# Weight chunks requested by GpSimd on its own queue, with a reordered head, middle and end, in a float32 kernel of 16 images

**Profile.** One profiled execution on the slowest core, in us unless ns is written; L12 is line 12 of the kernel. 1 busy time (PEld: TensorE's weight loads), 2 busy tenths in 40 slices (PEclk: granted clock), 3 DMA queues, 4 the chain that ended last, 5 costly groups with the idle time before them and its releaser, 6 DMA issues.

```text
span 2400.2 us, 26315 instructions
## 1 busy us (share of the span) xinstructions
PE 2292.6 (96%) x9876; PEld 1823.3 (76%) x9876; DVE 1856.8 (77%) x2208; ACT 1371.5 (57%) x1480; POOL 107.1 (4%) x108
## 2 busy tenths in 40 slices
PE   5879999999999999999999999999999999999995
PEld 4668787777877777777887778777787777877784
DVE  7888678787787878786878768787678787787755
ACT  4667535764367724776356753577535774377721
POOL 0000000000000000000000000000000000000000
PEclk8989999999999999999999999999999999999998
DMA  6687757657577657765587465956757766577642
GB/s 233 217 296 247 261 182 294 232 205 278 173 264 252 245 196 260 249 247 200 195 302 257 176 217 196 343 195 217 266 186 286 242 224 250 205 268 262 221 147 105
DMA packets 175086, 557.55 MB, mean 232 GB/s; under 512 B 32496, under 2 KB 40944, under 8 KB 141680
## 3 DMA queue, kind: packets, MB, share of 16 engines
q1 hardware_dynamic: 149808, 508.65, 59.1%
q10 hardware_dynamic: 25152, 47.21, 5.5%
HBM read 483.94 MB, written 71.74 MB: 232 GB/s over the span
## 4 chain that ended last, share of the span: by engine, by line
PE 47%; issue 32%; DVE 9%; DMA 6%; ACT 3%; POOL 2%; SPq 0%; ACTq 0%; POOLq 0%; DVEq 0%
PE products L657 16%; PE products L659 15%; PE products L660 15%; DMA xs<-in_x 3%; DMA bc<-r_dram 2%; DVE grp L1058 2%; POOL scal L966 1%; PE small L571 1%; DMA r_dram<-scal 1%; DVE grp L1072 1%; DVE a_lo L998 1%; DVE ystat L1081 1%; DVE grp L1024 1%; ACT grp L704 1%; ACT a_hi L727 1%
## 5 line engine op out<-in xcount | busy, mean ns | idle before, releaser
L657 PE MATMUL products<-a_hi,wr 128*128 128x512 f32 x3168 | 1254.8, 396 | 40.2 <-DVE grp L1033 20.2
L659 PE MATMUL products<-a_hi,wr 128*128 128x512 f32 x3168 | 1238.4, 391 | 0.0
L660 PE MATMUL products<-a_lo,wr 128*128 128x512 f32 x3168 | 1237.0, 390 | 0.0
L657 PEld LDWEIGHTS products<-a_hi,wr 128*128 128x128 f32 x3168 | 597.9, 189 | 227.5 <-issue 95.8
L998 DVE TENSOR_TENSOR a_lo<-grp,a_hi 128x1536 fp32r<-128x1536 f32 x288 | 505.3, 1754 | 317.3 <-ACT a_hi L727 310.0
L727 ACT ACTIVATE a_hi<-grp 128x1536 fp32r<-128x1536 f32 x288 | 426.8, 1484 | 512.0 <-DVE grp L1024 278.0
L660 PEld LDWEIGHTS products<-a_lo,wr 128*128 128x128 f32 x3168 | 597.4, 189 | 126.4
L659 PEld LDWEIGHTS products<-a_hi,wr 128*128 128x128 f32 x3168 | 597.9, 189 | 118.5
L743 ACT ACTIVATE grp<-grp,vec 128x512 f32<-128x512 f32 x384 | 284.2, 804 | 191.7 <-DVE grp L1058 191.6
L1058 DVE TENSOR_TENSOR grp<-grp,bc 128x1536 f32<-128x1536 f32 x128 | 220.9, 1751 | 70.6 <-DMA bc<-r_dram 70.5
L704 ACT ACTIVATE grp<-products,vec 128x512 f32<-128x512 f32 x384 | 235.0, 679 | 2.3 <-PE products L660 2.0
(11 more groups left out here) (100 smaller groups left out, 564.3 us busy)
## 6 DMA issues: line engine op xcount, KB each, us to landing
wr<-w_dram SPq DMA_DIRECT2D x249, 1152.0 KB, 8.7
grp<-in_x SPq DMA_DIRECT2D x64, 768.0 KB, 12.9
grp<-in_x SPq DMA_DIRECT2D x32, 1536.0 KB, 13.4
out<-grp ACTq DMA_DIRECT2D x60, 768.0 KB, 7.4
xs<-in_x SPq DMA_DIRECT2D x42, 512.0 KB, 8.5
bc<-r_dram SPq DMA_DIRECT2D x64, 256.0 KB, 5.1
xs<-in_L_conv_W SPq DMA_DIRECT2D x35, 384.0 KB, 14.5
sq<-in_L_conv_W SPq DMA_DIRECT2D x32, 384.0 KB, 12.7
```

Of the source, the lines that this page charges most:

```text
L657: nc.tensor.matmul(acc, hi, a_hi[:, a, c, :], start=(fresh and c == 0), stop=False, skip_group_check=True)
L659: nc.tensor.matmul(acc, lo, a_hi[:, a, c, :], start=False, stop=False, skip_group_check=True)
L660: mm = nc.tensor.matmul(acc, hi, a_lo[:, a, c, :], start=False, stop=(c == HALF - 1), skip_group_check=True)
```

**Old kernel.**

| | before |
|---|---|
| median of 3 runs | 2399.71 us |
| the profiled execution | 2401.93 us |
| its span | 2400.2 us |
| PE busy | 2292.6 us (96%) |
| DVE busy | 1856.8 us (77%) |
| ACT busy | 1371.5 us (57%) |
| POOL busy | 107.1 us (4%), 108 instructions |
| mean granted clock of TensorE | 0.985 |
| weight chunks requested by SP | 249 of 1152.0 KB, 8.7 us to landing |
| queue of SP's DMA (q1) | 508.65 MB, 59.1% of the 16 engines' span |

**Computes.**

```python
def _L0_conv_ref(x, W1, b1, g1, beta1, W2, b2, g2, beta2, W3, b3):
    h = jnp.transpose(x, (0, 2, 3, 1))
    h = jnp.einsum('bhwc,oc->bhwo', h, W1) + b1
    h = jax.nn.gelu(_layernorm(h, g1, beta1), approximate=False)
    h = jnp.einsum('bhwc,oc->bhwo', h, W2) + b2
    h = jax.nn.gelu(_layernorm(h, g2, beta2), approximate=False)
    h = jnp.einsum('bhwc,oc->bhwo', h, W3) + b3
    return jnp.transpose(h, (0, 3, 1, 2))

def _L1_conv_ref(x, W, b):
    x_se = x.mean(axis=(2, 3))
    x_se = jnp.einsum('bc,oc->bo', x_se, W) + b
    return x * hardsigmoid(x_se)[:, :, None, None]

x = x + _L0_conv_ref(_gn(x), W1, b1, g1, beta1, W2, b2, g2, beta2, W3, b3)
x = x + _L1_conv_ref(_gn(x), W, b)
```

**Modification.** For pairs two to eight the chunk requests move from SP's program to GpSimd's, on semaphores of their own, at the same steps; GpSimd's reciprocal roots are now placed at steps 3 and 4 of the job, behind that step's request. In the first pair SP still requests. Besides: the excitation of the odd image is spread over steps 3, 4, 6 and 7 of role 1 and step 2 of role 2; the normalisations 1 and 2 go behind the addition of step 6 in roles 1 and 2 after the first pair, and `low(n + 1, 0)` ahead of normalisation 3; x planes are requested and taken at other steps; W2's halves 2 and 3 are transposed at plane 2 instead of 0; in the head the statistics of x go ahead of W1's sums; at the end ScalarE copies the mean into SBUF, and four channels' blocks are scaled by VectorE and two by ScalarE, each stored by one DMA, from two queues.

```diff
 def loads_of_slot(i):
...
-    return sum(1 for c in range(FAST, i + 1) if c % W_SLOTS == i % W_SLOTS)
+    return sum(1 for c in range(FAST if i < 32 else 32, i + 1) if c % W_SLOTS == i % W_SLOTS)
...
 W2_PIECES = ["W11", "W12", "W22", "S1", "S3", "S2", "S4"]
-W2_TURN = {(0, 7, 1): (0, 1), (1, 1, 0): (2, 3), (1, 3, 2): (4, 5), (1, 4, 1): (6, 7), (1, 5, 1): (8, 9),
+W2_TURN = {(0, 7, 1): (0, 1), (1, 1, 2): (2, 3), (1, 3, 2): (4, 5), (1, 4, 1): (6, 7), (1, 5, 1): (8, 9),
            (1, 6, 2): (10, 11)}
...
 STAGES = 4
+END_DVE = 4
 N_W2 = 3 * FAST
...
-XS_LOAD = {(4, 8): (0,), (5, 1): (1,), (5, 4): (2,), (5, 5): (3,), (5, 7): (4, 5)}
+XS_LOAD = {(4, 8): (0,), (5, 1): (1,), (5, 3): (2,), (5, 4): (3,), (5, 6): (4,), (5, 7): (5,)}
...
...
...
...
                             if i == 2 * FAST + 2:
                                 pieces = store_pieces(pieces, N_W2)
-                            if i >= FAST:
+                            if FAST <= i < 32:
                                 load_chunk(i)
-                    elif (r, k) == (4, 1):
-                        load_chunk(32 * q + 31)
-                    elif r == 5 and k >= 6 and nxt:
-                        load_chunk(32 * (q + 1) + k - 6)
+                    elif (n, k) == (4, 1):
+                        load_chunk(31)
                     if (r, k) == (3, 5):
...
-            for o in range(T):
-                if o < HALF:
-                    sp.wait_ge(out_ready, T * (B - 1) + o + 1)
-                else:
-                    sp.wait_ge(out2_ready, o - HALF + 1)
-                for tile in range(TILES):
-                    sp.dma_start(out_v[B - 1, :, o:o + 1, tile * TOK:(tile + 1) * TOK],
-                                 grp[:, place(PAIRS - 1, "Yb"), tile, o:o + 1, :]).then_inc(end_stored, 16)
+            for o in range(END_DVE):
+                sp.wait_ge(out_ready, T * (B - 1) + o + 1)
+                sp.dma_start(out_v[B - 1, :, o, :].rearrange("p (a n) -> p a n", a=TILES),
+                             grp[:, place(PAIRS - 1, "Yb"), :, o, :]).then_inc(end_stored, 16)
             wait_stored(sp, B - 1)
-            sp.wait_ge(end_stored, 16 * T * TILES)
+            sp.wait_ge(end_stored, 16 * T)
...
                 else:
-                    pe.wait_ge(w_loaded[i % W_SLOTS], 16 * loads_of_slot(i))
+                    pe.wait_ge((w_loaded if i < 32 else v_loaded)[i % W_SLOTS], 16 * loads_of_slot(i))
                 pe.wait_ge(op_ready, m + 1)
...
                 mm.then_inc(wt_ready, 1)
+            gx_sum(0, 0)
+            gx_sum(0, 1)
             for m in range(2):
...
                 nc.tensor.matmul(small[:, 0:1], ones[:], wmean[:, 8 + m:9 + m], start=True, stop=True).then_inc(b_made, 1)
-            gx_sum(0, 0)
-            gx_sum(0, 1)
             for n in range(JOBS):
                 for k in range(1, steps(n) + 1):
...
-            def excite(im, half):
+            def excite(im, first, end):
                 g = place(im // 2, "Yb" if im % 2 else "Ya")
                 act.wait_ge(gate_ready, im + 1)
-                for o in range(HALF * half, HALF * (half + 1)):
+                for o in range(first, end):
                     t = grp[:, g, :, o, :]
...
                         .then_inc(out_ready, 1)
-                act.wait_ge(out_ready, T * im + HALF * (half + 1))
+                if end % HALF:
+                    return
+                half = end // HALF - 1
+                act.wait_ge(out_ready, T * im + end)
                 for tile in range(TILES):
...
                         if r == 2 and q > 0:
-                            excite(2 * q - 1, 1)
+                            excite(2 * q - 1, 5, 6)
                     if k == 3:
                         if late:
...
                         if r == 1 and q > 0:
-                            excite(2 * q - 1, 0)
+                            excite(2 * q - 1, 0, 2)
                     if k == 4:
...
                         if r == 0 and q > 0:
                             prep(2 * q + 1, 0)
+                        if r == 1 and q > 0:
+                            excite(2 * q - 1, 2, 3)
                     if k == 5:
...
                         if r == 0 and q > 0:
                             prep(2 * q + 1, 3)
+                        if r == 1 and q > 0:
+                            excite(2 * q - 1, 3, 4)
                     if k == 7:
                         if n == 0:
...
                         if n == 0:
                             prep(1, 3)
+                        if r == 1 and q > 0:
+                            excite(2 * q - 1, 4, 5)
                     weights(n, k)
...
                     if r == 5 and k == 6:
-                        excite(2 * q, 0)
+                        excite(2 * q, 0, 3)
                     if k == 7 and (r == 4 or nxt):
...
                     if r == 5 and k == 7:
-                        excite(2 * q, 1)
+                        excite(2 * q, 3, 6)
...
             for n, v in enumerate((b1, b2, b3, g1, g2, beta1, beta2, Lb)):
                 act.dma_start(vec[:, n, :], v.rearrange("(p t) -> p t", p=P)).then_inc(vec_loaded, 16)
-            for tc in range(HALF + 1):
+            for tc in range(T):
                 take_row(tc)
             high_w1(0)
-            for tc in range(HALF + 1, T):
-                take_row(tc)
-            high_w1(1)
             prep(0, 0)
             high(0, 0)
+            high_w1(1)
             high(0, 1)
             for n in range(JOBS):
...
                     job_plain(n)
+            act.wait_ge(mean_made, 1)
+            act.wait_ge(xstat_ready, 12 * B)
+            nc.scalar.activation(xs[:, 0:C].rearrange("p (j t) -> p t j", t=T),
+                                 products[:].rearrange("p a b -> p (a b)")[:, 0:C].rearrange("p (t j) -> p t j", t=T),
+                                 ACT.Copy).then_inc(mean_copied, 1)
             act.wait_ge(gate_ready, B)
-            for o in range(HALF, T):
+            for o in range(END_DVE, T):
                 t = grp[:, place(PAIRS - 1, "Yb"), :, o, :]
...
                     .then_inc(out2_ready, 1)
+                act.wait_ge(out2_ready, o - END_DVE + 1)
+                act.dma_start(out_v[B - 1, :, o, :].rearrange("p (a n) -> p a n", a=TILES), t).then_inc(end_stored, 16)
...
+            def load_chunk(i):
+                j = i % 32
+                pool.wait_ge(p_done, chunk_end(i - W_SLOTS))
+                pool.dma_start(wr[:, i % W_SLOTS].bitcast(F32), w_dram[j // 14, j % 7] if j < 28 else w3_dram[j - 28]) \
+                    .then_inc(v_loaded[i % W_SLOTS], 16)
             def x_rstd(im):
...
             for n in range(JOBS):
                 q, r = n // 6, role(n)
-                if n > 0 and fast(n - 1):
-                    ln_rstd(n - 1, 0)
-                    ln_rstd(n - 1, 1)
-                if r == 5:
-                    y_rstd(2 * q)
-                    if q + 1 < PAIRS:
-                        x_rstd(2 * q + 2)
-                if r == 0 and q > 0:
-                    x_rstd(2 * q + 1)
-                    y_rstd(2 * q - 1)
-                if n == 0:
-                    x_rstd(1)
+                nxt = q + 1 < PAIRS
+                for k in range(1, steps(n) + 1):
+                    if fast(n) and n >= 6:
+                        load_chunk(chunk_at(n, k) + LEAD)
+                    elif (r, k) == (4, 1) and q > 0:
+                        load_chunk(32 * q + 31)
+                    elif r == 5 and k >= 6 and nxt:
+                        load_chunk(32 * (q + 1) + k - 6)
+                    if n > 0 and fast(n - 1) and k in (3, 4):
+                        ln_rstd(n - 1, k - 3)
+                    if r == 5 and k == 3:
+                        y_rstd(2 * q)
+                        if nxt:
+                            x_rstd(2 * q + 2)
+                    if r == 0 and q > 0 and k == 3:
+                        x_rstd(2 * q + 1)
+                        y_rstd(2 * q - 1)
+                    if n == 0 and k == FAST:
+                        x_rstd(1)
             y_rstd(B - 1)
...
                 low(n, 2)
+                t_sum(n, 3)
                 s_sum1(2, "S3", "W11", "W21", ALU.subtract)
...
                     if k == 5:
                         low(n, 6)
-                        if late:
+                        if late and (r == 3 or n <= W3_JOB):
                             normalise(n - 1, 1)
...
                     if k == 6:
                         add(n, 1)
+                        if r in (1, 2) and n > W3_JOB:
+                            normalise(n - 1, 1)
+                            normalise(n - 1, 2)
+                        low(n + 1, 0)
                         if late:
                             normalise(n - 1, 3)
-                        low(n + 1, 0)
                         if r == 0:
...
                         else:
+                            if nxt:
+                                x_stats(q, 2)
```

(44 more changed lines are left out.)

**Estimate beforehand.** The prediction took TensorE, busy for 96% of the span, to bound the kernel. Gains of 12 us inside the pairs, 5 in the head and 3 at the end made 20 us, so 2380 us, range 2364 to 2396.

**Effect.** The kernel now needs 3.8% more time.

The changed kernel took 2489.60 us (median of 4 runs, 2485.07 to 2499.22) against 2399.22 us before. The ratio is 1.038, with a 95% interval of 1.0348 to 1.0413: 90 us slower, where 20 us faster was forecast. The profiled execution took 2499.22 us, 10 us more than the median, so its waits may stand somewhat high beside those of the other kernels. Its mean granted clock was 0.967, against 0.985 before.

The account below looks back on a forecast made before the run.

Parts of the forecast that it names:

- The frame: Whole kernel: TensorE bounds it, busy 96% of the span; only gaps inside the pairs and the head and end can change.
- the new order of that work: Inside pairs two to eight: moved normalisations and excitations gain 1.5 to 2 us per pair, 12 us over seven.
- the weights' own queue: Weight requests of pairs two to eight: brings little, as TensorE waited 6.4 us for weights; a 1 us request costs nothing.
- Normalisations behind the addition: Pairs two to eight, 14 places: two normalisations on VectorE go behind the addition they delay; part of the 12 us gain.
- The additions' wait of 20.2 us: Inside the pairs: TensorE waited 15 times for the addition at L1033, late because two normalisations stand ahead on VectorE.
- Excitations spread over role 1: Role 2, step 2: ScalarE spends 3.49 us on three excitations ahead of the second variance; two of three move away.
- the way to a slower time that I named: All seven pairs: GpSimd's requests take over 2 us each, powers, normalisations and products come late, 2412 us; slower 0.09.
- Head: Before and around the first product at 37.89 us: about 2 us from VectorE's work moved, 3 us from later half turns.
- the later half turns: Head: they relieve TensorE's 9.9 us wait at L598 by 3 us.
- End: Last six sums: 1 us each from SBUF instead of 1.49, minus a 1 us copy; with wider stores 3 us in all.

**Why the prediction was wrong.**

The frame held: TensorE is the limit, head and end are small, and inside a pair the time is set by how long TensorE stands for VectorE and ScalarE. The main cause of the loss is the new order of that work, which was forecast to gain 12 us. With SP requesting all weights again and the order kept as changed, the kernel took 2466.25 us, 66 us more than the kernel before it was timed against. Its two main parts, put into the old kernel one at a time, cost 25 and 39 us. The second cause is the weights' own queue, forecast at nothing: put into the old kernel alone it cost 40 us (2439.83 against 2400.23 us), on top of the new order 23 us. The 66 and the 23 us are the 90 us.

- **Normalisations behind the addition, forecast as a gain (with the excitations, 12 us).** This is the step that failed first. The additions' wait of 20.2 us was put down to the two normalisations ahead of them, and that reading was right for the addition of step 6: moved ahead of them it began 4.6 us before the end of step 6's matmuls instead of 0.3, and its stall was gone. What the prediction did not follow is what comes behind. With that order moved alone the kernel took 2431.21 us against 2406.59 us, and the additions' wait grew to 32.6 us, because the addition of step 7 was made late. Gelu, next high part, next low part and next addition form one chain over ScalarE and VectorE that begins with a normalisation; it now began 1.6 us later, and the stall moved to the next job's start, where it is longer (in the fourth pair 1.51 us behind role 1 and 3.30 us behind role 2, in place of 0.64 and 1.97 us one step earlier).
- **Excitations spread over role 1, forecast as relief for ScalarE.** Alone they cost 39 us (2446.01 against 2406.59 us), the larger part of the new order. At the old place, step 3, ScalarE had no more urgent work for the 3.49 us of three excitations; at step 4 one excitation and two store requests delay a copy and a high part for which VectorE waits 4.95 us instead of 2.40. The 3.49 us block was read from the row, the slack around it was not. The output stores also landed in 10.8 instead of 7.4 us, and ScalarE waited 12.6 us for buffers that were being stored; the runs do not divide the 39 us between the two. With both moves undone in the changed kernel it took 2450.09 us, 40 us less.
- **What a stall costs.** I counted idle time only. In the changed kernel, with 3.65 us idle the granted clock was 0.50 in the next 4 us and 0.82 in the 4 us after, by my estimate 2.7 us more; in the old one, with 1.63 us idle, it stayed at 1.00. The Trainium skill, "TensorE: Matmul & The Clock Gate", section "Part 1: The HAM clock gate (the "warmup" mystery)", describes a clock whose default is the throttled state, released by activity; these rows agree. Of the 97 us by which the profiled spans differ, 62.6 us are more idle time of TensorE and 34.7 us more busy time for the same matmuls, at a mean granted clock of 0.967 in place of 0.985.
- **The queue, counted as nothing.** Right was that a request itself is cheap: 0.55 us in the mean. So the way to a slower time that I named, requests of over 2 us that delay the powers, is not what happened; but with the requests alone on GpSimd 11 of 56 powers did begin late, 15.6 us together, behind requests that waited for their step. Wrong was to price the queue by TensorE's waits for weights (6.4 us). With the queue alone weights land in 6.4 us in place of 8.7, the output stores in 8.9 in place of 7.4, ScalarE waits 8.4 us in place of 0.2 for buffers that are being stored, and TensorE 18.4 in place of 2.2 us for ScalarE's copies.
- **The x planes' steps, not counted at all.** They caused most of TensorE's wait for x's means (48.5 us; 14.6 with the old steps). Undone in the changed kernel this gave only 11 us (2479.02 us), since 8 us of additions' waits and 4 us of copies' waits came in its place.
- **Head, forecast 5 us (2 for work on W1 taken out of VectorE's way, 3 for the later half turns).** The wait at the half turns fell from 9.9 to 6.3 us and the first product came 4.7 us earlier, at 33.19 us, but at 320 us the lead was 1.0 us: VectorE had the same work and almost no gaps, and the 5 us did not last. Part of it went at once: at 57.29 us TensorE stood 3.69 us for an addition of the first job, a wait that the old kernel did not have.
- **End, forecast 3 us.** 1.5 us; the sums took 0.96 us as estimated, the copy in front of them 1.51 us instead of 1, and the stores gave nothing to speak of.

The single costs do not add up exactly: 40 for the queue, 25 for the normalisations and 39 for the excitations make 104 us, before the planes, against 90 measured. The two parts of the order do add up (64 against 66 us); it is the queue and the order that overlap. The additions' waits show it: with the queue, the normalisations and the excitations moved alone they grew by 9.2, 12.4 and 18.3 us, in the changed kernel by 28.9 us. What stays open is how the queue's 40 us divide between the transfers that share the DMA engines and GpSimd's powers behind the requests: the late powers add up to 15.6 us, to which the slower clock behind a stall would come, and no kernel was run that has the one without the other.

**What to carry to other kernels.**

A wait at the limiting engine names the operation that came last, and bringing that one forward can make the next one late: before an operation is moved, follow what comes behind it over both helper engines until the next one that the limiting engine needs. A block of work on a helper is harmless where it fills a wait and costly in front of a copy for which another engine stands, however small it is; here spreading it was worse than one block. Moving the large transfers onto a queue of their own made them land sooner and ScalarE's output stores later, so price such a move by who waits for the transfers of each other queue, and by what stands behind the requests on the engine that now makes them.

**What the runs showed of the hardware.**

- A stall of 1.63 us left TensorE's granted clock at 1.00, one of 3.65 us was followed by 4 us at 0.50. Two further microseconds of waiting so cost nearly five there, by estimate. The length of the stall alone does not decide it: in the old kernel 2.08 us were once followed by 4 us at 0.58, in the changed kernel with SP requesting 3.47 us by 4 us at 1.00.
- A request of 1152 KB takes GpSimd 0.55 us in the mean, and the transfer lands sooner from its queue than from SP's: 6.4 in place of 8.7 us in the old kernel, 6.2 in place of 7.8 us in the changed one. ScalarE's output stores of 768 KB then land later (8.9 in place of 7.4 us, 9.5 in place of 7.5 us); the spread of 256 KB on SP's queue does not (5.1 us in both forms of the old kernel).
- Six sums over 768 elements took 1.49 us each with one operand read from PSUM with a stride and 0.96 us each from SBUF in order; a copy in between took 1.51 us.
